# The tail of a four-layer kernel: order of the last sample's normalisation, transposes and first gate product

### Which function is being tuned?

```python
def _rmsnorm(x):
    return x * rsqrt(mean(x * x, axis=-1, keepdims=True) + EPS)
def _ada_rmsnorm(x, t, gamma_w, beta_w):
    gamma = (t @ gamma_w.T)[:, None, :]
    beta = (t @ beta_w.T)[:, None, :]
    return gamma * _rmsnorm(x) + beta
def _swiglu(x, gate_w, hidden_w, out_w, out_b):
    return silu(x @ gate_w.T) * (x @ hidden_w.T) @ out_w.T + out_b
...
x = x + a_alpha * _attention(_ada_rmsnorm(x, t, attn_gamma_w, attn_beta_w), W_q, W_k, W_v, W_o)
f_alpha = (t @ ffn_alpha_w.T)[:, None, :]
return x + f_alpha * _swiglu(_ada_rmsnorm(x, t, ffn_gamma_w, ffn_beta_w), gate_w, hidden_w, out_w, out_b)
```

### What was edited?

In the last pass the transposes of the second half move from step 12 to step 14, behind the first gate product (step 13) and ahead of the first hidden product (step 14). On VectorE the normalisation of the first half comes ahead of the scaling of sample 6's last output; the sum of that output into the residual, which GpSimd did, is done by VectorE right behind the scaling; the normalisation of the second half comes behind the rounding of the first, and the rounding of the second half behind the first silu. GpSimd's sum of the output bias waits until the second half is rounded. The idle matmuls are 18 in place of 16, and 12 more stand behind the transposes of the first half.

```diff
--- before.py
+++ after.py
@@ -1081,7 +1081,9 @@
     WO_BANK = lambda b, i: S[:, i, :] if b == LAST else M[i]
     ENTRY_T, QK, V = (2, 3), (7, 8, 9, 10), (11, 12)
     OUT_T, WO = lambda b: 2 if b == NB else 4, lambda b: (3, 4) if b == NB else (5, 6)
-    EXIT_T = (11, 12)
+
+    NORM_C = lambda b: (9, 12) if b == NB else (9, 10)
+    EXIT_T = lambda b: (11, 14) if b == NB else (11, 12)
     ENTRY_FILL, OUT_FILL = (M[0], T), (T, M[0])
     NEGATE = 5
 
@@ -1435,12 +1437,14 @@
                         if step == OUT_T(b):
                             out_transposes(b - 1, 0)
                             out_transposes(b - 1, 1)
-                        if step in EXIT_T:
-                            exit_transposes(b - 1, EXIT_T.index(step))
+                        if step in EXIT_T(b):
+                            exit_transposes(b - 1, EXIT_T(b).index(step))
                     if leave_before and step in OUT_1(b):
                         mlp_out(b - 2, 1, OUT_1(b).index(step))
                     if b == NB and step == OUT_1(b)[3]:
-                        keep_busy(16)
+                        keep_busy(18)
+                    if b == NB and step == EXIT_T(b)[0]:
+                        keep_busy(12)
                     if leave:
                         if step in WO(b):
                             project_o(b - 1, WO(b).index(step))
@@ -1624,8 +1628,8 @@
                             split_o(b - 1, 1)
                         if step - 2 in WO(b):
                             mean_squares_c(b - 1, WO(b).index(step - 2))
-                        if step in EXIT_T:
-                            modulate_c(b - 1, EXIT_T.index(step))
+                        if step in EXIT_T(b):
+                            modulate_c(b - 1, EXIT_T(b).index(step))
                         for name, half, n in unit(step):
                             if name == "gate":
                                 tanh(b - 1, half, n)
@@ -1760,11 +1764,11 @@
                 dve.tensor_tensor(scaled, bank_i[:, :].rearrange("p (t d) -> p t d", t=2),
                                   alpha[:, b % 2, which, :].unsqueeze(1).to_broadcast([P, 2, D]),
                                   ALU.mult).then_inc((wo_scaled, out_scaled)[which], 1)
-                if b == LAST and which == 0:
-                    dve.wait_ge(wo_scaled, b * 2 + i + 1)
+                if (b, which) == (LAST, 0) or (b, i, which) == (LAST - 1, 1, 1):
+                    dve.wait_ge((wo_scaled, out_scaled)[which], b * 2 + i + 1)
                     part = k.xres[:, b, i * 512:(i + 1) * 512]
                     dve.tensor_tensor(part, scaled.rearrange("p t d -> p (t d)"), part, ALU.add)\
-                       .then_inc(x4_ready, 1)
+                       .then_inc((x4_ready, x5_ready)[which], 1)
 
             def silu(b, half, i):
 
@@ -1807,7 +1811,7 @@
                     if leave_before:
                         if step == 0:
                             times_hidden(b - 2, 1, 3)
-                        if step == OUT_1(b)[3] + 1:
+                        if step == (10 if b == NB else OUT_1(b)[3] + 1):
                             scale(b - 2, 1, 1)
                     if entry:
                         if step == 0 and b:
@@ -1822,13 +1826,15 @@
                             rest_o(b - 1, 1)
                         if step - 1 in WO(b):
                             scale(b - 1, WO(b).index(step - 1), 0)
-                        if step in (9, 10):
-                            normalise_c(b - 1, step - 9)
-                        if step in EXIT_T:
-                            round_c(b - 1, EXIT_T.index(step))
+                        if step in NORM_C(b):
+                            normalise_c(b - 1, NORM_C(b).index(step))
+                        if step in EXIT_T(b) and (b, step) != (NB, EXIT_T(b)[1]):
+                            round_c(b - 1, EXIT_T(b).index(step))
                         for name, half, n in unit(step - 1):
                             if name == "gate":
                                 silu(b - 1, half, n)
+                                if (b, step) == (NB, EXIT_T(b)[1]):
+                                    round_c(LAST, 1)
                             if name == "hidden":
                                 times_hidden(b - 1, half, n)
                             if name == "out" and n == 3:
@@ -1913,6 +1919,8 @@
             def add_bias(b):
                 pool.wait_ge(ab_ready, b + 1)
                 pool.wait_ge(c_xn, b * 4 + 4)
+                if b == LAST:
+                    pool.wait_ge(c_hi, NB * 2)
                 part = pick(k.xres, b, slice(None)).rearrange("p (t d) -> p t d", t=TT)
                 pool.tensor_tensor(part, part,
                                    alpha_bias[:, :].unsqueeze(1).to_broadcast([P, TT, D]),
@@ -1952,8 +1960,6 @@
                             add_scaled(b - 1, i, wo_scaled, x4_ready)
                     for half in range(2):
                         rms_of_c(b - 1, half)
-                        if b == NB and half == 0:
-                            add_scaled(b - 2, 1, out_scaled, x5_ready)
                     if b < NB:
                         for half in range(2):
                             rest_c(b - 1, half)
```

### Where does the old version spend its time?

One profiled execution on the slowest core, in us unless ns is written; L12 is line 12 of the kernel. 1 busy time (PEld: TensorE's weight loads), 2 busy tenths in 40 slices (PEclk: granted clock), 3 DMA queues, 4 the chain that ended last, 5 costly groups with the idle time before them and its releaser, 6 DMA issues.

```text
span 1129.8 us, 18705 instructions
## 1 busy us (share of the span) xinstructions
PE 1064.7 (94%) x6978; PEld 726.8 (64%) x6978; DVE 717.6 (64%) x1071; ACT 625.3 (55%) x979; POOL 375.0 (33%) x312
## 2 busy tenths in 40 slices
PE   5779999999998889999999999999999999989988
PEld 2137887787865435666666666566666666646778
DVE  1257877676477787666666756766666675665252
ACT  0126776766666666555646645555564664555431
POOL 0024466455430742313212412331321241223233
PEclk9979999999999999999999999999999999999999
DMA  9991111101311532211311221121131122100000
GB/s 337 411 279 61 38 39 38 38 19 39 94 52 43 171 85 72 83 39 48 119 51 39 86 74 53 67 80 39 48 121 49 39 86 75 54 14 2 19 11 19
DMA packets 50137, 88.36 MB, mean 78 GB/s; under 512 B 9144, under 2 KB 21432, under 8 KB 47808
## 3 DMA queue, kind: packets, MB, share of 16 engines
q1 hardware_dynamic: 45568, 82.97, 22.4%
q10 hardware_dynamic: 4480, 4.20, 1.5%
HBM read 63.79 MB, written 23.09 MB: 77 GB/s over the span
## 4 chain that ended last, share of the span: by engine, by line
PE 65%; issue 3%; DVE 3%; ACT 3%; POOL 1%; POOLq 0%; ACTq 0%; DVEq 0%
PE fill_pair L81 13%; PE bank L1316 11%; PE fill_pair L82 10%; PE fill_pair L83 10%; PE score_pair L1304 8%; PE score_pair L1285 5%; PE bank L1324 2%; ACT probs L1572 1%; PE score_pair L81 1%; PE score_pair L83 1%; PE score_pair L82 1%; DVE maxes L1717 1%; DVE act_t_lo L1743 1%; PE bank L1347 1%; PE bank L419 1%
## 5 line engine op out<-in xcount | busy, mean ns | idle before, releaser
L1717 DVE TENSOR_REDUCE maxes<-score_pair 128x2 f32<-128x1024 f32 x238 | 291.5, 1225 | 194.7 <-PE score_pair L1285 193.8
L1572 ACT ACTIVATE probs<-score_pair 128x1024 f32<-128x1024 f32 x250 | 255.3, 1022 | 200.5 <-PE score_pair L1304 200.4
L1888 POOL TENSOR_TENSOR hid_lo<-full_c,hid_hi 128x512 fp32r<-128x512 f32 x64 | 83.3, 1301 | 267.0 <-ACT hid_hi L1595 267.0
L81 PE MATMUL fill_pair<-act_t_hi,wt_hi 128*128 128x256 f32 x512 | 156.8, 306 | 2.4 <-DVE act_t_hi L1694 2.4
L82 PE MATMUL fill_pair<-act_t_lo,wt_hi 128*128 128x256 f32 x512 | 145.2, 284 | 0.0
L83 PE MATMUL fill_pair<-act_t_hi,wt_lo 128*128 128x256 f32 x512 | 144.9, 283 | 0.0
L1316 PE MATMUL bank<-probs,v 128*32 128x512 f32 x1024 | 137.3, 608 | 0.3 <-ACT probs L1572 0.2
L81 PEld LDWEIGHTS fill_pair<-act_t_hi,wt_hi 128*128 128x128 f32 x512 | 98.0, 191 | 60.7 <-issue 57.2
L1304 PE MATMUL score_pair<-stack_q,stack_k 49*128 49x512 f32 x500 | 124.4, 494 | 6.4 <-ACT probs L1572 6.2
L81 PE MATMUL score_pair<-up_hi,h_hi 128*128 128x512 f32 x256 | 104.6, 409 | 1.3 <-POOL h_lo L893 1.3
L83 PE MATMUL score_pair<-up_hi,h_lo 128*128 128x512 f32 x256 | 100.3, 392 | 0.0
(11 more groups left out here) (196 smaller groups left out, 2022.5 us busy)
## 6 DMA issues: line engine op xcount, KB each, us to landing
qk_scratch<-split SPq DMA_DIRECT2D x32, 512.0 KB, 2.8
stack_q<-qk_scratch SPq DMA_DIRECT2D x192, 64.0 KB, 2.2
stack_k<-qk_scratch SPq DMA_DIRECT2D x192, 64.0 KB, 2.2
stage<-wdd_t SPq DMA_DIRECT2D x8, 1024.0 KB, 9.0
stage<-wdu_t SPq DMA_DIRECT2D x8, 1024.0 KB, 11.6
xt<-x_t SPq DMA_DIRECT2D x8, 512.0 KB, 3.9
xres<-x SPq DMA_DIRECT2D x8, 512.0 KB, 5.7
wt_raw<-pieces SPq DMA_DIRECT2D x8, 512.0 KB, 4.5
```

The lines of the kernel that those rows point to most:

```text
L81: pe.matmul(out, left[0], right[0], start=start, stop=False)
L1572: act.activation(probs[:, t % 2, 2 * jj:2 * jj + 2, :], pair[:, :, :], ACT.Exp, scale=DH ** -0.5).then_inc(exp_ready, 1)
L1717: dve.tensor_reduce(out[:, :, 4 * jj + t], pair[:, :, :], axis=AX.X, op=ALU.max).then_inc(max_ready, 1)
L1888: pool.tensor_tensor(out, value, hi, ALU.subtract)\
```

### How fast was the old version?

| what | value |
| --- | --- |
| time, median of 3 runs (lowest to highest) | 1132.87 us (1132.84 to 1132.98) |
| the profiled execution: its time, and its span | 1131.66 us, 1129.8 us |
| TensorE busy in the span | 1064.7 us (94%) |
| VectorE, ScalarE, GpSimd busy | 717.6, 625.3, 375.0 us |
| 16 matmuls of keep_busy (L1389): start, duration | 1079.51, 2.08 us |
| reciprocal root of the first half (L1880, L1884): start, end on GpSimd | 1079.52, 1080.69 |
| scaling of sample 6's last output (L1760) on VectorE: start, duration | 1079.98, 0.69 us |
| transposes of the first half (L1347): start, duration, idle before | 1082.50, 0.66, 0.92 us |
| modulation of the first half (L1544), two instructions: start, duration | 1083.20, 1.02 us |
| transposes of the second half (L1347): start, duration, idle before | 1084.36, 0.63, 1.20 us |
| subtraction for the low part, first half (L1697): start, duration | 1086.55, 0.69 us |
| first gate product: start of its first matmul, idle before | 1087.34, 2.35 us |
| first tanh (L1589), then first silu (L1772): start, duration | 1090.28, 0.60; 1090.91, 0.69 us |
| tanh of the second, third and fourth pair: start | 1093.39, 1096.50, 1099.61 |
| pitch of matmuls in a product, at full and at the lower clock | 0.12, 0.21 us |

### What was predicted before the run?

TensorE is nearly always busy from 1087.34 us, so the first gate product's start and speed set the time. Terms 2.7 + 1.3 - 0.9 + 0.3 give about 3.4 us earlier: 1129.5 us, range 1128.6 to 1131.1.

### Faster or slower?

About level: a run takes 0.33% less time than it did.

The changed kernel takes 1129.54 us (median of 12 runs, 1126.92 to 1131.67); the kernel before, run beside it, takes 1133.39 us (12 runs). The ratio is 0.9967 with a 95% interval of 0.9959 to 0.9974, so the gain is 0.33%, or 3.7 us (2.9 to 4.6).

The account below looks back on a forecast made before the run.

Parts of the forecast that it names:

- the 3.4 us forecast at the tanh of the third pair: Total gain at the third tanh: 2.7 + 1.3 (less rounding) - 0.9 + 0.3 us; some 2 us if the clock falls.
- a normalisation of 1.72 us and a cast of 2.27 us: First half's VectorE work ahead of the gate product: long only beside GpSimd's sums; the second half's take 0.62 and 0.42 us.
- the start of the gate product 2.7 us earlier: End of the serial chain over four engines: gate product at about 1084.65 us, 2.7 us earlier.
- the second half's transposes and rounding: Within the first products: transposes ahead of the first hidden product, rounding holding the second, some 0.45 us each.
- small waits that vanish: Ahead of the third tanh: small waits disappear, a gain of 0.3 us.
- 1.3 us to the clock: At the gate product: 12 more idle matmuls keep full clock, so some 14 matmuls take 0.12 instead of 0.21 us.

### Why was the prediction right, and where a step of it was not?

The main cause of the 3.7 us is that two sums of GpSimd no longer run beside VectorE's work on the way to the first gate product. With these two sums moved, in the old order of transposes and with the old 16 idle matmuls, the kernel took 0.9961 of the time before (0.9947 to 0.9975), against 0.9967 for the whole change. The time forecast, 1129.5 us, met the 1129.54 us measured, and the 3.4 us forecast at the tanh of the third pair met 3.37 us in the traces, though one term of that sum had the wrong cause. That they met so closely is partly luck: the kernel before took 1132.87 us where the forecast started from and 1133.39 us beside the changed one, and the 3.37 us come from a trace of before in which the clock fell. Against a trace of the kernel before with idle matmuls added, in which the clock held, the same difference is 2.17 us (18.42 less 16.25).

- The prediction said that a normalisation of 1.72 us and a cast of 2.27 us were long only because GpSimd summed beside them. This was right. In the changed kernel they take 0.62 and 0.43 us; with the bias sum alone put later, the cast took 0.43 us and the normalisation, whose sum was not moved, still 1.73. The Trainium skill, "SBUF — State Buffer", section "Who interferes with whom", says that a VectorE instruction in a 2-port mode, which a cast and a `tensor_scalar` can enter, contends with GpSimd for a shared pair of ports, that whoever issues first gets it for the whole instruction, and that the other is blocked. The traces agree in the times: the cast started 0.37 us after the bias sum and ended 0.30 us after it. In which mode it ran they do not show.
- It put the start of the gate product 2.7 us earlier. The traces show 2.73 (from 10.46 to 7.73 us behind VectorE's first scaling of sample 7's attention output).
- It charged the second half's transposes and rounding, which now lie within the first products, with 0.9 us at the tanh of the third pair, less 0.3 us for small waits that vanish. With the old order put back into the changed kernel, the gate product started at the same time and that tanh came 0.62 us earlier: the balance of 0.6 us was right. So the part of the change that the document's title names, the gate product ahead of the second half's transposes, is a small loss beside the same idle matmuls. Without them it saves 0.19 us at the start of the product (7.52 against 7.71 us), and the tanh still comes 0.43 us later (16.04 against 15.61).
- It gave 1.3 us to the clock, and this to the added idle matmuls. This step failed. Without them the changed kernel had 2.34 us of idleness ahead of the gate product, and the granted clock stayed at 1.00; its time was 0.9965 of before, as with them. In the kernel before the idle matmuls alone gave a ratio of 0.9999 (0.9989 to 1.0008), and in the old order of transposes the kernel with both sums moved took 0.9967 of before with them and 0.9961 without. No single pair has intervals that exclude all of 0.1%, but none of the three shows a gain. In the new order they cost 0.21 us in the traces, since the 18 ahead of the first transposes hold these back. The size of the term was right in the one trace: 14 matmuls at 0.21 us pitch, the 1.2 GHz level, and none after.

How much of the clock's 1.3 us is in the medians is open. Counted without it, the change brings 2.1 us by the traces (the tanh of the third pair at 18.4 in place of 19.6 us before, 10.46 plus the 7.9 us that the same way takes at full clock, against 16.25 after). The measured gain is 2.9 to 4.6 us. So some of it probably is there. It may come from the sums as well, which cut TensorE's idle time ahead of the product from 4.47 us (0.92, 1.20 and 2.35) to 1.87 us (1.42 and 0.45), but this is not shown: with the bias sum alone put later the idle time was 2.13 us (0.93 and 1.20) and the clock fell, while with 2.34 us in the changed kernel without its added idle matmuls it held.

In this stretch the clock was read in one trace of each kernel, and no run settles how often it falls there. The granted clock averaged over a whole execution is known for each: 0.9925 with the idle matmuls alone (mean of ten) and 0.9926 in the kernel before beside it (fourteen), so there too they show nothing. But this average counts falls elsewhere as well, as from 30 to 100 us, where the trace of before has 0.90 and the trace after 1.00. The Trainium skill, "TensorE: Matmul & The Clock Gate", section "What's actually happening", says of a kernel's first matmuls that how many of them are slow differs between runs of one kernel. No run here shows this, as each kernel has one trace; between two kernels, the same 2.3 us of idleness was followed by 14 slow matmuls in the kernel before and by none in it with the idle matmuls added.

### What carries over to other kernels?

Where the same VectorE instruction has two durations in one trace (0.42 and 2.27 us here), look at what GpSimd does at that moment. Moving that work behind the chain costs next to nothing if nobody waits for it. Look at each neighbour by itself: with only the residual sum moved, VectorE's subtraction ran into the bias sum (2.71 in place of 0.69 us), and with only the bias sum moved, the normalisation was still held by the residual sum (1.73 in place of 0.62 us). The two moves brought the gate product forward by 0.74 and 1.83 us alone and by 2.75 us together. Filler matmuls should be tried by themselves before a gain is put down to them.

### What did the runs show of the hardware that was not expected?

A subtraction on VectorE with both inputs in SBUF took 2.71 in place of 0.69 us when it started 0.22 us after a GpSimd sum had. It ended 0.54 us after that sum. In the other direction the GpSimd sum took 2.81 us when it started 0.14 us after such a subtraction, in place of 2.38 us, the median of the eight such sums in that trace, and of 2.34 us when it started ahead of the cast. A `scalar_tensor_tensor` with one input in PSUM, from 1090.88 us in the changed kernel, ran in its usual 0.69 us within that same sum. The clock's fall did not follow the idle time ahead of the product: 2.35 us in the kernel before and it fell, 2.34 and 2.33 us in two others and it did not; and with 1.20 us of idleness ahead of the second transposes it fell before them in the kernel with the late bias sum (they took 1.09 us) and not in the kernel before (0.63 us), where it fell only later.
